# Entry of the attention layers: target factors of the second chunk by a broadcasting load, first counts turned among the factor products, features scaled by GpSimd

### What is the reference?

```python
def _gat_layer(x, src, dst, W, a_src, a_dst, b):
    N = x.shape[0]
    H, C = a_src.shape
    h = (x @ W).reshape(N, H, C)
    alpha_s = jnp.einsum('nhc,hc->nh', h, a_src)
    alpha_d = jnp.einsum('nhc,hc->nh', h, a_dst)
    e = jax.nn.leaky_relu(alpha_s[src] + alpha_d[dst], NEG_SLOPE)
    m = jax.ops.segment_max(e, dst, num_segments=N)
    m = jnp.where(jnp.isfinite(m), m, 0.0)
    ex = jnp.exp(e - m[dst])
    den = jax.ops.segment_sum(ex, dst, num_segments=N)
    alpha = ex / (den[dst] + 1e-16)
    msg = h[src] * alpha[:, :, None]
    out = jax.ops.segment_sum(msg, dst, num_segments=N)
    return out.reshape(N, H * C) + b
...
for l in range(W.shape[0]):
    x = jax.nn.relu(_gat_layer(x, src, dst, W[l], att_src[l], att_dst[l], bias[l]))
```

### Which lines change?

The target factors of the first chunk alone (13 blocks, 1664 targets) are made by products, in four units of 416 targets where there were eight of 400. The factors of the second chunk are taken from the projection's own logits: VectorE adds the maximum (far), ScalarE takes the exponential, VectorE clips it, TensorE transposes it, ScalarE copies it out and stores it to DRAM (factors), and four loads with a broadcast over the partitions bring it into the second part of u_row while the first chunk's steps run. The loads of the first three counts are issued at the start of the layer. The first counts are turned after the third unit and the second after the fourth, and the first side copy stands between ScalarE's third and fourth bend (a bend is the four exponentials of a unit). GpSimd scales the features in place of VectorE. ScalarE's register loads for the route come after the last bend, and on each engine one register load fewer stands ahead of the branch. Waits that keep the general path in order are left out below.

```diff
@@ -66,9 +66,12 @@
     GFROM = (0, GB[0])
     GCMAX = GB[0] * P
     GR = 3
-    GLOADS = [len(range(r, NGC * NB, GR)) for r in range(GR)]
-    NU = 8
-    GW = NR // NU
+    GLOADS = [len(range(r, NGC * NB, GR)) - 1 for r in range(GR)]
+    LSTEPS = NGC * NB
+    NU = 4
+    GW = GB[0] * P // NU
     WS = 8
     PIECES = [(0, at, min(4, GB[0] - at), 4 + at // 4) for at in range(0, GB[0], 4)] +              [(1, GB[0] + q * GB[1] // GQ, GB[1] // GQ, q) for q in range(GQ)]
@@ -98,6 +101,8 @@
         snaps = nc.dram_tensor("snaps", (P, WALK + 1, P), F32).ap()
         counts = nc.dram_tensor("counts", (NR, NR), F32).ap()
+        factors = nc.dram_tensor("factors", (HEADS, GB[1], P), F32).ap()
@@ -216,6 +221,8 @@
             chosen = sb("chosen", [P, WS, GCMAX], F32, span)
             u_row = sb("u_row", [P, HEADS, NR], F32, span)
             h_gain = sb("h_gain", [P, NB, P], F32, span)
+            far = sb("far", [P, HEADS, GB[1]], F32, span)
+            far_rows = sb("far_rows", [HEADS * GB[1], P], F32, span)
             y_sb = chosen[:, 3:5, :].rearrange("p a f -> p (a f)")[:, 0:NB * D].rearrange("p (b f) -> p b f", f=D)
         acc = psum("acc", [P, 8, 512])
@@ -346,6 +361,17 @@
         def pieces_for(b):
             return next(j + 1 for j, (_, at, k, _) in enumerate(PIECES) if at + k > b)
+        def free(n, f):
+            return s_ct, f * (LSTEPS - 2) + n - 1
+        def aside(eng, n, f, l):
+            if n == 0:
+                eng.wait_ge(s_aside, l + 1)
+            else:
+                eng.wait_ge(s_side, f * (LSTEPS - 1) + n)
         def heads(ap):
             return ap.rearrange("p (h c) -> p h c", h=HEADS)
@@ -449,14 +475,30 @@
                     load(i, slots, True)
             sp.wait_ge(s_kept, STEPS + RING)
             with sp.Fori(0, LAYERS) as l:
+                sp.wait_ge(s_cat, l + 1)
+                for n, (c, b) in enumerate(GAT_STEPS[0:GR]):
+                    sp.dma_start(c16[:, n, 0:GB[c] * P].rearrange("p (b f) -> p b f", f=P),
+                                 counts16[b, :, GFROM[c]:GFROM[c] + GB[c], :]).then_inc(s_pre[n], 16)
                 sp.wait_ge(s_route, l + 1)
                 stand(sp)
                 general = sp.value_load(route[0:1, 0:1], min_val=0, max_val=1)
-                g = sp.value_load(route[0:1, 1:2], min_val=0, max_val=LAYERS)
                 f = sp.value_load(route[0:1, 2:3], min_val=0, max_val=LAYERS)
                 with sp.If(general == 1):
+                    g = sp.value_load(route[0:1, 1:2], min_val=0, max_val=LAYERS)
...
@@ -492,8 +534,20 @@
                                 load(c, i * RING + j, j)
                 with sp.Else():
                     for n, (c, b) in enumerate(GAT_STEPS):
-                        if n >= GR:
-                            sp.wait_ge(s_ct, f * len(GAT_STEPS) + n - GR + 1)
+                        if n < GR:
+                            continue
+                        if n - GR < 2:
+                            sp.wait_ge(s_first, 2 * l + n - GR + 1)
+                        else:
+                            sp.wait_ge(*free(n - GR, f))
+                        if n % 3 == 1 and n // 3 <= HEADS:
+                            h = n // 3 - 1
+                            stand(sp)
+                            sp.wait_ge(s_stored, 16 * (l + 1))
+                            stand(sp)
+                            sp.dma_start(u_row[:, h, GB[0] * P:NR], factors[h:h + 1].rearrange("h b f -> h (b f)").partition_broadcast(P)
+                                         ).then_inc(s_near, 16)
                         sp.dma_start(c16[:, n % GR, 0:GB[c] * P].rearrange("p (b f) -> p b f", f=P),
                                      counts16[b, :, GFROM[c]:GFROM[c] + GB[c], :]).then_inc(s_fc[n % GR], 16)
             sp.wait_ge(s_fin, 1)
@@ -543,12 +597,17 @@
                         pool.sem_inc(s_kept, 1)
             with pool.Fori(0, LAYERS) as l:
+                pool.wait_ge(s_sce, 2 * l + 1)
+                nc.gpsimd.tensor_tensor(h_gain[:].rearrange("p b (h c) -> p (b h) c", h=HEADS),
+                                        h_sb[:].rearrange("p b (h c) -> p (b h) c", h=HEADS),
+                                        gain[:].rearrange("p b h -> p (b h)").unsqueeze(2).to_broadcast([P, NB * HEADS, HS]),
+                                        ALU.mult).then_inc(s_gain, 1)
                 pool.wait_ge(s_route, l + 1)
                 stand(pool)
                 general = pool.value_load(route[0:1, 0:1], min_val=0, max_val=1)
-                g = pool.value_load(route[0:1, 1:2], min_val=0, max_val=LAYERS)
                 f = pool.value_load(route[0:1, 2:3], min_val=0, max_val=LAYERS)
@@ -558,7 +617,7 @@
                     stand(pool)
                     for n, (c, b) in enumerate(GAT_STEPS):
                         w = GB[c] * P
-                        pool.wait_ge(s_side, f * len(GAT_STEPS) + n + 1)
+                        aside(pool, n, f, l)
                         pool.wait_ge(s_lifted, f * len(GAT_STEPS) + n + 1)
                         out_w = chosen[:, (n * HEADS + SIDE) % WS, 0:w]
                         nc.gpsimd.tensor_tensor(out_w, out_w, c_side[:, n % 2, 0:w], ALU.mult).then_inc(s_pooled, 1)
@@ -784,11 +843,33 @@
                     last.then_inc(s_lp, 1)
                 pe.wait_ge(s_wad, l + 1)
                 stand(pe)
+                def turn(n, c, b, f=None):
+                    if n < GR:
+                        pe.wait_ge(s_pre[n], 16 * (l + 1))
+                    else:
+                        pe.wait_ge(s_fc[n % GR], 16 * (f * GLOADS[n % GR] + n // GR))
+                    if n >= 2:
+                        pe.wait_ge(s_chosen, (f * LSTEPS + n - 1) * SIDE)
+                        aside(pe, n - 2, f, l)
+                    if n == 1:
+                        pe.wait_ge(s_farm, 2 * l + 2)
+                    for k in range(GB[c]):
+                        last = nc.tensor.transpose(psC[n % 2][:, k * P:(k + 1) * P], c16[:, n % GR, k * P:(k + 1) * P], ident16[:])
+                    last.then_inc(s_first if n < 2 else s_ct, 1)
                 for i in range(NU):
                     for h in range(HEADS):
                         pe.wait_ge(s_adre, (l * NU + i) * HEADS + h + 1)
                         nc.tensor.matmul(psS[:, h, 0:GW], wad[:, h, :], featT[:, i * GW:(i + 1) * GW],
                                          start=True, stop=True).then_inc(s_adr, 1)
+                    if i == 1:
+                        pe.wait_ge(s_far, l + 1)
+                        stand(pe)
+                        nc.tensor.transpose(acc[0:HEADS * GB[1], 7, 0:P], far[:].rearrange("p h b -> p (h b)"), ident[:]).then_inc(s_farT, 1)
+                    if i == 2:
+                        turn(0, *GAT_STEPS[0])
                     if i == 0:
                         pe.wait_ge(s_ext, l + 1)
@@ -796,13 +877,14 @@
                         pe.wait_ge(s_diag, l + 1)
                         nc.tensor.matmul(acc[:, 4, 0:2 * HEADS + 1], ones[0:2 * HEADS + 1, :], diag[0:2 * HEADS + 1, :],
                                          start=True, stop=True).then_inc(s_peak, 1)
+                turn(1, *GAT_STEPS[1])
                 pe.wait_ge(s_adre, (l + 1) * NU * HEADS + HEADS)
                 pe.wait_ge(s_route, l + 1)
                 stand(pe)
                 general = pe.value_load(route[0:1, 0:1], min_val=0, max_val=1)
-                g = pe.value_load(route[0:1, 1:2], min_val=0, max_val=LAYERS)
                 f = pe.value_load(route[0:1, 2:3], min_val=0, max_val=LAYERS)
                 with pe.If(general == 1):
+                    g = pe.value_load(route[0:1, 1:2], min_val=0, max_val=LAYERS)
                     with pe.Fori(0, NFC) as c:
                         with pe.Fori(0, NB) as b:
                             m = g * STEPS + c * NB + b
@@ -835,17 +917,6 @@
                 with pe.Else():
                     stand(pe)
-                    def turn(n, c, b):
-                        pe.wait_ge(s_fc[n % GR], 16 * (f * GLOADS[n % GR] + n // GR + 1))
-                        if n >= 2:
-                            pe.wait_ge(s_chosen, (f * len(GAT_STEPS) + n - 1) * SIDE)
-                            pe.wait_ge(s_side, f * len(GAT_STEPS) + n - 1)
-                        for k in range(GB[c]):
-                            last = nc.tensor.transpose(psC[n % 2][:, k * P:(k + 1) * P], c16[:, n % GR, k * P:(k + 1) * P], ident16[:])
-                        last.then_inc(s_ct, 1)
-
-                    turn(0, *GAT_STEPS[0])
-                    turn(1, *GAT_STEPS[1])
                     pe.wait_ge(s_gain, l + 1)
                     stand(pe)
@@ -872,13 +943,13 @@
                     END = len(GAT_STEPS) - 1
                     for n, (c, b) in enumerate(GAT_STEPS):
                         if n + 2 < len(GAT_STEPS):
-                            turn(n + 2, *GAT_STEPS[n + 2])
+                            turn(n + 2, *GAT_STEPS[n + 2], f)
```

(76 more changed lines are left out.)

### What does the profiler show before the change?

The page is one execution under the profiler, slowest core; times in us unless marked ns, Lnnn a source line. Parts: engine busy times, 40 slices in busy tenths (PEclk is TensorE's granted clock), DMA queues, the critical chain, the costliest instruction groups (busy, mean ns, idle before and its releaser), DMA issues.

```text
span 2222.9 us, 46274 instructions
## 1 busy us (share of the span) xinstructions
PE 1635.5 (74%) x16539; PEld 978.7 (44%) x16539; DVE 1983.9 (89%) x1731; ACT 1548.0 (70%) x2148; POOL 604.9 (27%) x294
## 2 busy tenths in 40 slices
PE   3433378888799999999994766776766767766764
PEld 2322248888655555555552422333432334322332
DVE  9787769999799998999898499998699997799997
ACT  1111038888778887888784688886788886888884
POOL 1000000000011111111110166554166553366562
PEclk8655589999999999999997899999999999999998
DMA  1000015655566565666561122220122220222220
GB/s 41 1 0 0 0 70 233 245 235 237 205 119 113 101 111 101 109 106 107 102 112 21 47 78 77 72 75 28 61 77 75 75 73 16 70 78 76 73 78 22
DMA packets 220502, 195.71 MB, mean 88 GB/s; under 512 B 103494, under 2 KB 184518, under 8 KB 220352
## 3 DMA queue, kind: packets, MB, share of 16 engines
q1 hardware_dynamic: 138352, 173.13, 24.0%
q0 software_dynamic: 82000, 20.49, 9.5%
HBM read 104.69 MB, written 88.85 MB: 87 GB/s over the span
## 4 chain that ended last, share of the span: by engine, by line
DVE 56%; PE 20%; issue 19%; ACT 3%; DVEq 1%; DMA 1%; POOL 1%; SPq 0%; ACTq 0%; POOLq 0%
DVE chosen L1459 24%; DVE wts L1290 6%; DVE hot L1250 6%; PE acc L692 6%; DVE key L1162 4%; DVE wts L1285 4%; DVE key L1163 3%; DVE cnt L1279 3%; PE acc L790 3%; PE acc L855 3%; PE acc L618 2%; PE acc L782 1%; PE acc L700 1%; PE acc L844 1%; PE acc L728 1%
## 5 line engine op out<-in xcount | busy, mean ns | idle before, releaser
L1459 DVE SCALAR_TENSOR_TENSOR chosen<-u_row,knee,acc 128x1664 f32<-128x1664 f32 (+1 forms) x450 | 807.7, 1875 | 24.7 <-ACT c_side L1072 20.3
L564 POOL TENSOR_TENSOR chosen<-chosen,c_side 128x1664 f32<-128x1664 f32 (+1 forms) x150 | 486.3, 3242 | 514.2 <-ACT chosen L1079 514.2
L855 PE MATMUL acc<-chosen,h_gain 128*32 128x384 f32 (+1 forms) x4800 | 450.0, 516 | 11.5 <-DVE chosen L1459 9.2
L540 POOL DMA_DIRECT2D counts<-cnt x125 | 109.6, 877 | 1066.8 <-DVE cnt L1279 843.7
L844 PE MATMUL acc<-ident,c 128*128 128x128 bf16 x1875 | 137.4, 227 | 255.3 <-DVE chosen L1459 244.6
L1076 ACT ACTIVATE chosen<-u_row,neg_knee 128x1664 f32<-128x1664 f32 (+1 forms) x150 | 244.4, 1629 | 100.9 <-PE acc L855 100.9
L1250 DVE TENSOR_TENSOR hot<-stair,vals 128x4096 bf16<-128x4096 bf16 x128 | 281.9, 2276 | 0.5 <-DVE hot L1241 0.5
L692 PE MATMUL acc<-hot 128*128 128x128 bf16 x4096 | 252.0, 220 | 31.9 <-DVE hot L1250 31.7
L844 PEld LDWEIGHTS acc<-ident,c 128*128 128x128 bf16 x1875 | 111.3, 101 | 359.1 <-DVE chosen L1459 346.5
L700 PE MATMUL acc<-qk_all 32*128 32x512 f32 x2000 | 249.6, 472 | 7.9 <-ACT wts L986 2.9
L692 PEld LDWEIGHTS acc<-hot 128*128 128x128 bf16 x4096 | 231.0, 98 | 52.9 <-ACT held L977 50.2
(11 more groups left out here) (201 smaller groups left out, 1642.5 us busy)
## 6 DMA issues: line engine op xcount, KB each, us to landing
snaps<-held SPq DMA_DIRECT2D x128, 512.0 KB, 3.2
r_in<-snaps SPq DMA_DIRECT2D x626, 64.0 KB, 2.0
c<-counts SPq DMA_DIRECT2D x75, 416.0 KB, 3.2
c<-counts SPq DMA_DIRECT2D x75, 384.0 KB, 3.1
counts<-cnt POOLq DMA_DIRECT2D x125, 160.0 KB, 3.4
out_dram<-chosen SPq DMA_DIRECT2D x1, 1152.0 KB
edge<-in_src_dram SPq DMA_DIRECT2D x1, 390.6 KB
edge<-in_dst_dram SPq DMA_DIRECT2D x1, 390.6 KB
```

What stands on the lines that cost most here:

```text
L564: nc.gpsimd.tensor_tensor(out_w, out_w, c_side[:, n % 2, 0:w], ALU.mult).then_inc(s_pooled, 1)
L855: return nc.tensor.matmul(acc[HS * h:HS * h + HS, q, 0:w], h_gain[:, b, HS * h:HS * h + HS], chosen[:, (n * HEADS + h) % WS, q * w:(q + 1) ...
L1459: nc.vector.scalar_tensor_tensor(chosen[:, (n * HEADS + h) % WS, 0:w], u_row[:, h, GFROM[c] * P:GFROM[c] * P + w], knee[:, b, h:h + 1], ps ...
```

### How fast was the old version?

| what | value |
|---|---|
| time, median of 3 | 2225.88 us (2224.12 to 2226.4) |
| time of the profiled execution | 2224.5 us |
| its span | 2222.9 us |
| granted TensorE clock, mean | 0.918 of full speed |
| DVE (VectorE) busy | 1983.9 us, 89% |
| PE (TensorE matmul) busy | 1635.5 us, 74% |
| ACT (ScalarE) busy | 1548.0 us, 70% |
| POOL (GpSimd) busy | 604.9 us, 27% |
| DVE chosen L1459 on the chain that ended last | 24% of the span |
| DMA | 195.71 MB, mean 88 GB/s |

### Faster or slower?

Run time went down by 1.0%.

The changed kernel takes 2202.11 us (median of 4; before 2225.24 us), a ratio of 0.9895 with a 95% interval of 0.9878 to 0.9912: 23.1 us faster. The span of the profiled execution fell from 2222.9 to 2198.5 us, by 24.4 us.

The account below looks back on a forecast made before the run. VectorE's wait for factors, chained on TensorE's products, was taken to bound each layer's entry. 17.2 - 5.1 = 12.1 us a layer, taken as 11.5, gave 34.5 us in three layers: 2191 us, range 2184 to 2202.

Parts of the forecast that it names:

- the units on TensorE: At each attention layer's entry, removing four of eight units of factor products saves 11.0 us a layer.
- The order: Layer entry: issue, turn and copy (6.2 us) leave the end; turn 1.6, copy 0.9, clipping 0.99, branch 0.5 come back.
- turn and copy: Layer entry: back on the path come the turn between units two and three, 1.6 us, and the unhidden copy, 0.9.
- GpSimd's scaling is off the path: Layer entry: scaling 3200 elements on GpSimd takes 6.5 us from the first factors on, well ahead of the first sum.
- unseen waits: Layer entry: the summed gain of 12.1 us a layer was taken as 11.5 for waits not seen.
- The broadcasting loads: During the first chunk's steps: four loads of 786 KB land in about 6 us each, a whole chunk ahead of use.

Follow-up runs that it names:

- run 1664: Not a follow-up run: the words say that VectorE's clips process 1664 elements in 1.03 us.

### Why was the prediction right in its direction and too large in its size?

The change made the kernel 23.1 us faster (2225.24 to 2202.11 us). The main cause is that four of the eight units of factor products (a unit is the eight matmuls that make the factors of 400 or 416 targets) are gone from the path at each layer's entry. With the new order but eight units, and the scaling on VectorE, the first step came 10.3 us later in each entry than with four units and the small tile far, which holds the second chunk's factors. The new order alone (the first counts turned and copied among the units, register loads behind the last exponentials) gave 3.9 to 4.3 us an entry. Together that is 43.0 us in three entries, and a kernel with just these parts took 2183.77 us. Of this gain the third part of the change, the scaling on GpSimd, took back 18.7 us in three entries (58.07 us from lift, an early VectorE operation of an entry, to the first step, where there are 39.34 with the scaling on VectorE).

- **Faster, by the units on TensorE: right.** The forecast took 11.0 us off an entry for four units, and gave back 0.3 for wider ones and 0.8 for the small transpose: 9.9 us net. 10.3 us were measured.
- **The order: right in direction, too small.** It was forecast that 6.2 us leave the end of the entry and 4.0 us of turn, copy, clip and branch come back, 2.2 us net. The entries showed 3.9 to 4.3 us net with eight units in the new order. The mis-sized term is turn and copy, charged 1.6 + 0.9 = 2.5 us: they put 0.94 us between the last two units. The turn took 0.73 us at the full granted clock, and while ScalarE copied, TensorE's products ran ahead, so that the four exponentials behind the copy took 2.06 us together. That is 1.6 us of the difference of 1.7 to 2.1; the rest is not traced.
- **GpSimd's scaling is off the path: this step failed.** The forecast put the move from VectorE to GpSimd at nothing. It asked whether GpSimd would be done before the first sum (it was: it took 5.58 us, where 6.5 had been estimated). It did not ask what GpSimd's operation does to VectorE while it runs. A one-element VectorE operation that reads two SBUF operands was held for 5.18, 5.44 and 5.47 us, each time until GpSimd ended. Behind it in VectorE's program stands the clip (a maximum and a minimum) of far, and behind that TensorE's transpose of far and units two and three, the last two of the four. With GpSimd's scaling made to wait for that clip the operation took 0.15 us and the kernel 2182.61 us; with the scaling back on VectorE, 0.15 us and 2183.77 us. With the scaling moved to GpSimd in the kernel before, the same operation was held for 4.66 to 4.94 us, but no product of TensorE stands behind it there, and the time stayed (2225.37 beside 2225.55 us).
- **The cost of the hold has two parts.** In the second entry TensorE idled 4.82 us for far. Then unit two ran at a granted clock of 0.63 of full speed, where the same unit had 1.00 without the idle time, and took 4.75 us in place of 2.96. The third entry has the same two parts (4.83 us idle, 4.97 us for the unit). In the first entry the transpose came 3.3 us later and the unit took 1.5 us longer: TensorE idled less, since unit one took 4.75 us there, with and without the hold, at a granted clock of 0.64 and 0.62.
- **That the time met the range is luck.** 34.5 us were forecast, 2191 us, with a range of 2184 to 2202 us; 2202.11 us is its very edge. Without the hold the gain was 42 to 43 us and the time 2182.6 to 2183.8 us, just below the range, since the order gave more than was counted and 0.6 us an entry had been kept back for unseen waits. The hold, which the forecast did not have, took 18 to 19 us of that. Two errors of opposite sign partly cancelled.
- **The broadcasting loads: right.** A load of 768 KB (the forecast's 786, counted in units of 1024 bytes) landed in 4.4 us where 6 had been estimated, the count loads kept their 3.2 us, and the steps only shifted: the mean of chosen, VectorE's operation of a step, was 1873 ns after and 1875 before.

The windows that show the clock (stretch, length, busy us and instructions of PE, PEld, DVE, ACT and POOL, granted clock, DMA share, GB/s), of the change in the second entry, unit one, the idle time, unit two, unit three:

```profile
1554.30:1557.30 3.00, 3.00 (x8) 1.41 (x8) 1.51 (x4) 3.00 (x9) 1.33 (x1) 1.00 0.00 0
1557.30:1562.20 4.90, 0.08 (x2) 0.07 (x1) 4.76 (x6) 0.89 (x2) 4.25 (x1) 1.00 0.00 0
1562.40:1567.00 4.60, 4.60 (x11) 2.28 (x11) 1.57 (x2) 2.08 (x4) 0.00 (x0) 0.63 0.04 9
1567.60:1570.50 2.90, 2.90 (x13) 1.53 (x11) 1.03 (x1) 2.78 (x5) 0.00 (x0) 1.00 0.46 150
```

The same of the third entry, the idle time and unit two:

```profile
1874.70:1879.50 4.80, 0.00 (x0) 0.03 (x1) 4.66 (x6) 0.83 (x2) 4.19 (x1) 0.72 0.00 0
1879.80:1884.50 4.70, 4.70 (x10) 2.33 (x10) 1.51 (x2) 1.99 (x4) 0.00 (x0) 0.60 0.04 9
```

And of units one and two of the second entry with the scaling on VectorE:

```profile
1551.70:1554.70 3.00, 3.00 (x10) 1.63 (x11) 1.38 (x9) 3.00 (x9) 0.00 (x0) 1.00 0.00 0
1554.70:1557.60 2.90, 2.90 (x13) 1.54 (x12) 2.90 (x2) 2.40 (x6) 0.00 (x0) 1.00 0.06 14
```

In the second stretch above TensorE does next to nothing for 4.9 us, while VectorE is shown busy 4.76 us: 4.26 of them are the held operation. In the second entry the granted clock is still full through the idle time and falls as unit two runs (0.50 of full speed from 1563 to 1566 us); in the third it has fallen before the idle time ends (0.50 from 1877 us on). In both it is full again for unit three, and with the scaling on VectorE, where TensorE did not idle ahead of the transpose, it stays full in the second entry. 0.63 is a mean between the two levels of 1.2 and 2.4 GHz, so most of unit two ran at the lower one.

Which operations hold each other can be read from the runs. With GpSimd's scaling beside them, a VectorE operation of two SBUF operands waited, and so did the clips, which have one SBUF operand and run 1664 elements in 1.03 us. The chosen operation, with its large operand u_row in SBUF and the counts in PSUM, was not held by GpSimd's multiplications of the steps: the longest of the 450 took 1949 ns, and the first one of the second entry, which ended before GpSimd's first multiplication began, took 1.95 us. The Trainium skill (SBUF — State Buffer, section on SBUF's two separate sides) states this as a lock of a port pair that VectorE and GpSimd share: it is taken by a VectorE operation with two SBUF inputs (against a GpSimd operation that reads SBUF) or in a two-port mode, whichever starts first keeps it for its whole instruction, and the other is fully blocked. This case's traces agree in both orders: 5.44 us for the one-element operation that came second, and 6.38 us in place of 5.58 for GpSimd when a clip of 1.02 us had started 0.08 us ahead of it. No run here shows in which mode the clips ran; that the hold comes from ports is the Trainium skill's account, and the runs show the hold itself.

### What carries over to other kernels?

Before work is moved from VectorE to GpSimd, look at what VectorE does in those microseconds and who waits for it: in this entry the move freed 3.5 us that were hidden and cost 4.9 to 7.1 us that were not, and a wait of GpSimd for the urgent clip won back all but 0.3 us of it. In these traces a VectorE instruction of one element that was shown busy for 5 us was not working: a GpSimd instruction ended within 0.01 us of it. Where one looks like that, look for such a partner. Give an engine that must make many small values for the start of a stage only those that the first half needs, and let a load bring the rest while that half runs: that was worth 10.3 us an entry here, of 26.7 to 28.9.

### What did the runs show of the hardware that was not expected?

- A held VectorE operation is counted as busy, not idle: 0.15 us of work stood as 5.44 us in the timeline and in the chain, with an idle time before it of 1.42 us put down to issue.
- GpSimd scaled 128x3200 f32 elements in 5.58 us, 1.74 ns an element of a partition, where its multiplication of 1664 elements with a bf16 operand took 3.35 us, 2.0 ns an element. VectorE needs 3.48 us for the same scaling.
- A pause of TensorE of 4.8 us was followed by a unit at 0.63 of the full granted clock, which cost 1.8 us beside the pause.
- Four broadcasting loads of 768 KB from 6 KB a head in DRAM took 4.4 us each (median), beside 3.2 us for 416 KB of counts.
